# One loop over sixteen slots in place of sixteen unrolled copies, in a fallback search that VectorE jumps over

## The chip, the cores and the metric

The kernel runs on one core of a Trainium2 chip. The core has five engines, each with an instruction stream of its own: TensorE (PE in the profile, its weight loads PEld), VectorE (DVE), ScalarE (ACT), GpSimd (POOL) and SyncE (SP), which here issues the DMAs. The streams meet through semaphores. Names with a q behind them (DVEq, ACTq, PEldq, POOLq, SPq) are the sequencers of these engines, where register arithmetic, branches, semaphore instructions and DMA issues run; they aren't counted as busy time of the engine. The metric is the device time of one execution in microseconds (us); lower is better.

## What is computed

One transformer layer with adaptive layer norm, on x of 2 x 1024 tokens x 128 channels: sparse attention with 16 heads of 8 channels, then a feed-forward stage that routes each token to one of 8 experts and adds a shared expert. What matters here is the attention: in each row of scores the upper half is kept (the k-th largest score is a threshold), and of those only what reaches a fixed threshold.

```python
scores = einsum('bhqd,bhkd->bhqk', q, k) / sqrt(D)      # 32 (batch, head) pairs, 1024 x 1024 each
kth    = top_k(scores, S // 2)[0][..., -1:]             # per row, the 512th largest
keep   = (scores >= kth) & (scores >= clip(thr, 0, 1))
attn   = softmax(where(keep, scores, -inf))
out    = attn @ v                                       # then Wo, bo, gate, residual, feed-forward
```

## The kernel before

Three stages follow each other: `prepare` (loads, layer norm, q, k and v in three bf16 parts to DRAM), `attention`, and `feed_forward`. Only `attention` is touched.

`attention` is a software pipeline over 16 pairs of heads (`PAIRS`). Each turn i of it has 16 slots n, one tile of 128 rows x 1024 columns each (8 tiles for each of two heads). In slot n PE makes the scores of a tile of pair i (line 908, called A below), DVE copies them out of PSUM to `Sc` and takes the row maximum into a column of `M` (line 767), and ACT counts with a Sign pass how many scores lie above the fixed threshold (line 614). Rows of which too many do need their k-th largest score. They are gathered, their scores are made once more (`Ss`, lines 838 to 855), a threshold is stepped towards the k-th largest by ACT and POOL together (lines 523 to 533, 632) and settled by DVE (lines 721 to 731). That is the search, spread over the slots of turn i for pair i-1. At the same time the softmax of pair i-2 runs through the same slots, four slots late: PE makes its scores in two forms (W, line 920, and U, line 933), ACT takes the exponential of W (line 608), DVE zeroes it where U is negative (line 776, tile `E`), and PE multiplies with the values (line 803).

At the end of slot 15 of a turn stands the point that the change touches. DVE has written the thresholds of the pair to `Tt` (lines 735, 739) and a flag that is positive when for some row the stepping failed or too many rows were gathered (line 734). DVE and PE both read that flag into a register (lines 743, 876) and branch:

```python
                    flag = dve.value_load(T.flag[0:1, 0:1], min_val=0, max_val=P * 2)
                    with dve.If(flag > 0):
                        exhaustive(i)
                    with dve.Else():
                        dve.sem_inc(fb_copied, 2 * SLOTS)
                        dve.sem_inc(fb_chain, FBN)
                    dve.sem_inc(t_final, 1)
```

`exhaustive(i)` (line 658) finds all thresholds of the pair by 36 bisection steps for each of 16 tiles. It stands in the stream between the branch (line 744) and the two increments of `Else` (lines 747, 748). On `t_final` (line 749) wait POOL, which makes rows for the next matmuls of the softmax from `Tt` (line 574 on), and SP, which loads the copies of q and k for the next search (`KS` and `QS`, line 423). PE transposes POOL's rows in slot 0 of the next turn (line 895), and DVE copies them out (line 756). The next turn begins on DVE with line 699, a copy of `M`, and goes on with line 767 of slot 0.

`iterations` (line 377) writes turns 0, 1 and 2 out, runs turns 3 to 14 as a loop with the turn in a register (`Fori`, line 380, on every engine), and writes turns 15 to 18 out. So there are twelve turns of the loop and eleven jumps back to its head. The search, with the flag's branch, runs in turns 1 to 16: `exhaustive` is in DVE's program five times, for turns 1, 2, the loop, 15 and 16.

Of the kernel before, what the change touches and what calls it, by code (L numbers as in the profile page):

```python
# [8 lines left out]
ALU = mybir.AluOpType  # L9
# [8 lines left out]
SLOTS = 2 * QT  # L18
# [22 lines left out]
SLACK = 2.0 ** -21  # L41
BISECT = 36
# [298 lines left out]
def attention(nc, T, qk_aug):  # L341
# [26 lines left out]
    fb_ready, fb_copied, fb_chain = sem("fb_ready"), sem("fb_copied"), sem("fb_chain")  # L368
    settled = sem("settled")
    FBN = SLOTS * (2 + 5 * BISECT + 4)  # L370
# [48 lines left out]
    with nc.Block() as block:  # L419
# [221 lines left out]
        def _(dve):  # L641
            def done(ins, s, value):

                ins.then_inc(s, 1)
                dve.wait_ge(s, value)
# [10 lines left out]
                                  rl.unsqueeze(3).broadcast_to([P, 2, QT // 2, D]), ALU.mult).then_inc(o_done, 1)  # L656

            def exhaustive(i):

                m = [0]  # L660

                def flink(ins):
                    m[0] += 1
                    done(ins, fb_chain, (i - 1) * FBN + m[0])
                for n in range(SLOTS):
                    for hf in range(2):
                        dve.wait_ge(fb_ready, (i - 1) * 2 * SLOTS + 2 * n + hf + 1)
                        dve.tensor_copy(T.Ss[:, hf * 512:(hf + 1) * 512], T.pM[:, :]).then_inc(fb_copied, 1)
                    dve.wait_ge(fb_copied, (i - 1) * 2 * SLOTS + 2 * n + 2)
                    flink(dve.tensor_copy(T.lo[:, :], T.thrc[:, :]))  # L670
                    flink(dve.tensor_scalar(T.stp[:, :], T.Mp[:, n:n + 1], 0.0, 1.0, ALU.max, ALU.add))
                    dve.sem_inc(settled, 1)
                    with dve.Fori(0, BISECT) as r:
                        base = (i - 1) * FBN + n * (6 + 5 * BISECT) + 2 + 5 * r
                        done(dve.tensor_tensor(T.mid[:, :], T.lo[:, :], T.stp[:, :], ALU.add), fb_chain, base + 1)
                        done(dve.tensor_scalar(T.Wm[:, :], T.Ss[:, :], T.mid[:, 0:1], None, ALU.is_ge, ALU.add,
                                               accum_out=T.cf[:, :]), fb_chain, base + 2)
                        done(dve.scalar_tensor_tensor(T.mid[:, :], T.cf[:, :], KEEP - 0.5, T.stp[:, :], ALU.is_ge, ALU.mult),
                             fb_chain, base + 3)
                        done(dve.tensor_tensor(T.lo[:, :], T.lo[:, :], T.mid[:, :], ALU.add), fb_chain, base + 4)  # L680
                        done(dve.tensor_scalar(T.stp[:, :], T.stp[:, :], 0.5, None, ALU.mult), fb_chain, base + 5)
                        dve.sem_inc(settled, 1)
                    m[0] += 5 * BISECT
                    flink(dve.tensor_scalar(T.mid[:, :], T.Mp[:, n:n + 1], 0.0, -SLACK, ALU.max, ALU.mult))
                    flink(dve.tensor_tensor(T.lo[:, :], T.lo[:, :], T.mid[:, :], ALU.add))
                    flink(dve.tensor_tensor(T.Tt[:, n:n + 1], T.lo[:, :], T.thrc[:, :], ALU.max))
                    flink(dve.tensor_copy(T.cf[:, :], T.lo[:, :]))
                dve.sem_inc(settled, 1)
                assert m[0] == FBN, (m[0], FBN)

            def search(i, n, place):

# [47 lines left out]
                if at == (15, 2):  # L740
                    dve.wait_ge(t_ready, i)
                    dve.sem_inc(settled, 1)
# [7 lines that stand above are left out]
# [718 lines left out]
```

## Time and profile before

| | us |
|---|---|
| time, median of 3 runs | 1327.13 (1326.19 to 1328.14) |
| span of the profiled execution | 1328.3 |
| PE busy | 1008.1 |
| DVE busy | 853.4 |
| ACT busy | 752.0 |
| POOL busy | 273.2 |
| `prepare` and turn 0, about | 100 |
| attention from turn 1 on, about | 970 |
| `feed_forward`, about | 260 |

The profile is that of one execution. A line of the timeline gives the start and the duration in us, the engine, the line of the kernel, the operation, the tile written and those read, and, in brackets, how long the engine stood idle before and what ended that; "issue" means that it waited for nothing that the profile shows. In a list of waits stand the total, the number of times and the longest one. A row of a table of stretches holds the stretch and its length, then the busy time and the number of instructions of PE, PEld, DVE, ACT and POOL, then TensorE's granted clock, the share of DMA time and GB/s.

### The profile page before, as it was taken

Reading aid. Unit: us, or ns where it says so; the run is one execution under the profiler, and the core shown is the slowest. Engines: PE = TensorE matmul, PEld = TensorE weight load, DVE = VectorE, ACT = ScalarE, POOL = GpSimd, SP = SyncE. Lnnn points to the kernel's source line nnn. Section 1 sums busy time; section 2 is a strip of 40 time slices with the busy share of each in tenths; the row PEclk is TensorE's granted clock in tenths of the full one; section 3 lists DMA queues with packets and bytes.
Section 4 is the critical chain, followed back from the end, with each engine's and each line's share of the span. In section 5 each row is a group of like instructions: output and inputs, shape, how many; then the busy total and the mean of one; then the engine's idle time right before and its main releaser. Section 6 shows DMA issues by size and latency. Waiting matters only on the chain. (4 is left out here: it accounts for less than half of the span.)

```text
span 1328.3 us, 17779 instructions
## 1 busy us (share of the span) xinstructions
PE 1008.1 (76%) x4667; PEld 368.7 (28%) x4667; DVE 853.4 (64%) x1412; ACT 752.0 (57%) x1128; POOL 273.2 (21%) x1156
## 2 busy tenths in 40 slices
PE   3675678676767767685767676777887859999998
PEld 2421222122222222121222222222222224444443
DVE  5566678686868677586868686867865633434524
ACT  1567678584958576675858495857856422121210
POOL 3303232231313131322213131313222000000000
PEclk9865579697878787787969787878968868999999
DMA  4620101101010101010010101010110000000000
GB/s 159 236 94 27 40 31 32 36 20 37 27 38 18 38 19 45 28 28 28 27 37 23 32 27 38 18 43 19 31 33 14 11 0 1 0 8 8 1 8 8
DMA packets 35139, 45.52 MB, mean 34 GB/s; under 512 B 4553, under 2 KB 20050, under 8 KB 35026
## 3 DMA queue, kind: packets, MB, share of 16 engines
q1 hardware_dynamic: 35026, 44.45, 11.1%
q14 instruction: 95, 0.78, 0.2%
q8 instruction: 18, 0.29, 0.1%
HBM read 33.56 MB, written 10.49 MB: 33 GB/s over the span
## 5 line engine op out<-in xcount | busy, mean ns | idle before, releaser
L608 ACT ACTIVATE E<-ps 128x1024 f32<-128x1024 f32 x256 | 261.5, 1021 | 248.0 <-PE ps L920 246.8
L776 DVE SCALAR_TENSOR_TENSOR E<-ps,E 128x1024 f32<-128x1024 f32 x256 | 312.4, 1220 | 57.5 <-PE ps L933 51.4
L767 DVE TENSOR_SCALAR_CACHE_REDUCE Sc<-ps 128x1024 f32<-128x1024 f32 x256 | 311.4, 1220 | 38.3 <-PE ps L908 28.2
L908 PE MATMUL ps<-KA,QA 72*128 72x512 bf16 x512 | 195.0, 472 | 166.3 <-DVE Sc L767 117.8
L614 ACT ACTIVATE junk_a<-Sc,negthr 128x1024 bf16<-128x1024 f32 x256 | 292.8, 1145 | 19.4 <-DVE Sc L767 11.5
L920 PE MATMUL ps<-QB,KB 102*128 102x512 bf16 x512 | 183.6, 445 | 55.6 <-ACT E L608 53.4
L933 PE MATMUL ps<-QB,KB 99*128 99x512 bf16 x512 | 179.6, 437 | 12.3 <-DVE E L776 11.0
L803 PE MATMUL ps<-E,V 128*32 128x512 f32 x1024 | 176.0, 767 | 3.2 <-DVE E L776 3.2
L1240 PE MATMUL ps<-xe,wT 128*128 128x512 f32 x256 | 122.6, 624 | 0.1
L908 PEld LDWEIGHTS ps<-KA,QA 72*128 72x128 bf16 x512 | 34.6, 106 | 281.3 <-DVE Sc L767 170.5
L632 ACT ACTIVATE junk_a<-Ss,tc 128x1024 bf16<-128x1024 f32 x80 | 92.3, 1154 | 32.4 <-POOL tc L533 32.3
L920 PEld LDWEIGHTS ps<-QB,KB 102*128 102x128 bf16 x512 | 48.7, 111 | 163.8 <-ACT E L608 103.6
L699 DVE COPY Mp<-M 128x16 f32<-128x16 f32 x16 | 2.8, 175 | 120.8 <-issue 120.7
L933 PEld LDWEIGHTS ps<-QB,KB 99*128 99x128 bf16 x512 | 50.6, 107 | 105.5 <-DVE E L776 52.0
L1019 ACT ACTIVATE mask<-ps 128x512 bf16<-128x512 f32 x32 | 18.6, 595 | 105.6 <-PE ps L1212 105.6
L1109 DVE TENSOR_TENSOR xe<-hT,mask 128x512 f32<-128x512 f32 x32 | 21.8, 690 | 74.1 <-PE ps L1240 71.1
L1240 PEld LDWEIGHTS ps<-xe,wT 128*128 128x128 f32 x256 | 48.1, 197 | 56.2 <-issue 55.5
L527 POOL TENSOR_SCALAR nd<-sg 128x1 f32<-128x1 f32 x80 | 15.2, 190 | 201.8 <-ACT junk_a L632 201.8
L1278 PE MATMUL ps<-hm,wT 128*128 128x512 f32 x128 | 56.4, 594 | 0.0
L614 ACT ACTIVATION_READ_ACCUMULATOR junk_a<-Sc,negthr 128x1 f32 x256 | 50.2, 196 | 0.0
L803 PEld LDWEIGHTS ps<-E,V 128*32 128x32 f32 x1024 | 22.0, 118 | 73.4 <-issue 62.9
L815 PE MATMUL ps<-osel,Osb 128*128 128x18 f32 x256 | 32.4, 260 | 8.5 <-ACT Ss L625 7.8
(218 smaller groups left out, 1027.5 us busy)
## 6 DMA issues: line engine op xcount, KB each, us to landing
qk_aug<-qkT SPq DMA_DIRECT2D x24, 384.0 KB, 4.0
QA<-qk_aug SPq DMA_DIRECT2D x32, 144.0 KB
KA<-qk_aug SPq DMA_DIRECT2D x32, 144.0 KB
KS<-qk_aug SPq DMA_DIRECT2D x32, 144.0 KB
QS<-qk_aug SPq DMA_DIRECT2D x32, 144.0 KB
QB<-qk_aug SPq DMA_DIRECT2D x32, 144.0 KB
KB<-qk_aug SPq DMA_DIRECT2D x32, 144.0 KB
nat<-in_ffn_down SPq DMA_DIRECT2D x1, 1024.0 KB
```

The source lines that it names most:

```text
L608: act.activation(T.E[:, (n + 1) % 4, :], T.pW[:, :], ACT.Exp).then_inc(e_ready, 1)
L614: act.activation(T.junk_a[:, m % 4, :], T.Sc[:, m % 4, :], ACT.Sign, bias=T.negthr[:, 0:1], accum_out=T.cnt[:, m:m + 1]).then_inc(a_counte ...
L632: act.activation(T.junk_a2[:, :], T.Ss[:, :], ACT.Sign, bias=T.tc[:, k:k + 1], scale=-1.0, accum_out=T.sg[:, k:k + 1]).then_inc(step_c, 1)
L767: dve.tensor_scalar(T.Sc[:, n % 4, :], a_bank(i, n), 1.0, None, ALU.mult, ALU.max, accum_out=T.M[:, n:n + 1]).then_inc(a_copied, 1)
L776: dve.scalar_tensor_tensor(T.E[:, n % 4, :], u_bank(i, n), 0.0, T.E[:, n % 4, :], ALU.is_ge, ALU.mult).then_inc(p_ready, 1)
L803: last = nc.tensor.matmul(T.pO[g:g + VW, :], T.V32[:, e, 2 * k + par, :], T.E[:, (n - 2 + par) % 4, c * 512:(c + 1) * 512], start=(k == 0) ...
L815: last = nc.tensor.matmul(T.pM[:, o:o + 2 * (D + 1)], T.Osb[:, t * P:(t + 1) * P], T.osel[:, :, :].rearrange("p c d -> p (c d)"), start=Tr ...
L908: last = nc.tensor.matmul(a_bank(i, n)[:, c * 512:(c + 1) * 512], T.QA[0:KROWS, ea, ta * P:(ta + 1) * P], T.KA[0:KROWS, ea, c * 512:(c + 1 ...
L920: last = nc.tensor.matmul(T.pW[:, c * 512:(c + 1) * 512], T.KB[0:WROWS, e, t * P:(t + 1) * P], T.QB[0:WROWS, e, c * 512:(c + 1) * 512], st ...
L933: last = nc.tensor.matmul(u_bank(i, n)[:, c * 512:(c + 1) * 512], T.KB[0:UROWS, e, t * P:(t + 1) * P], T.QB[0:UROWS, e, c * 512:(c + 1) * ...
L1240: last = nc.tensor.matmul(ps[:, f * 512:(f + 1) * 512], wT[:, k, e, f, :], T.xe[:, e % 2, :], start=(e == 0), stop=(e == E - 1))
L1278: last = nc.tensor.matmul(T.pO[:, :], wT[:, 2, e, f, :], rhs, start=(e == 0 and f == 0), stop=(e == E and f == FB - 1))
```

## The change

In `exhaustive`, the Python loop that wrote the search of the 16 slots out one after the other becomes one hardware loop with the slot n in a register. Columns of `Mp` and `Tt` are addressed by that register (`bass.ds(n, 1)`), and the values that its waits compare with are worked out from i and n in registers. Two increments of a semaphore that nobody waits for (`settled`) are added inside the loop. Nothing outside `exhaustive` is changed; the work that it does when it runs is the same.

```diff
             def exhaustive(i):
-                m = [0]
-                def flink(ins):
-                    m[0] += 1
-                    done(ins, fb_chain, (i - 1) * FBN + m[0])
-                for n in range(SLOTS):
+                with dve.Fori(0, SLOTS) as n:
+                    copies = (i - 1) * 2 * SLOTS + 2 * n
+                    links = (i - 1) * FBN + n * (6 + 5 * BISECT)
                     for hf in range(2):
-                        dve.wait_ge(fb_ready, (i - 1) * 2 * SLOTS + 2 * n + hf + 1)
+                        dve.wait_ge(fb_ready, copies + hf + 1)
                         dve.tensor_copy(T.Ss[:, hf * 512:(hf + 1) * 512], T.pM[:, :]).then_inc(fb_copied, 1)
-                    dve.wait_ge(fb_copied, (i - 1) * 2 * SLOTS + 2 * n + 2)
-                    flink(dve.tensor_copy(T.lo[:, :], T.thrc[:, :]))
-                    flink(dve.tensor_scalar(T.stp[:, :], T.Mp[:, n:n + 1], 0.0, 1.0, ALU.max, ALU.add))
+                    dve.wait_ge(fb_copied, copies + 2)
+                    dve.sem_inc(settled, 1)
+                    done(dve.tensor_copy(T.lo[:, :], T.thrc[:, :]), fb_chain, links + 1)
+                    done(dve.tensor_scalar(T.stp[:, :], T.Mp[:, bass.ds(n, 1)], 0.0, 1.0, ALU.max, ALU.add), fb_chain, links + 2)
                     dve.sem_inc(settled, 1)
                     with dve.Fori(0, BISECT) as r:
-                        base = (i - 1) * FBN + n * (6 + 5 * BISECT) + 2 + 5 * r
+                        base = links + 2 + 5 * r
...
-                    m[0] += 5 * BISECT
-                    flink(dve.tensor_scalar(T.mid[:, :], T.Mp[:, n:n + 1], 0.0, -SLACK, ALU.max, ALU.mult))
-                    flink(dve.tensor_tensor(T.lo[:, :], T.lo[:, :], T.mid[:, :], ALU.add))
-                    flink(dve.tensor_tensor(T.Tt[:, n:n + 1], T.lo[:, :], T.thrc[:, :], ALU.max))
-                    flink(dve.tensor_copy(T.cf[:, :], T.lo[:, :]))
+                    rest = links + 2 + 5 * BISECT
+                    done(dve.tensor_scalar(T.mid[:, :], T.Mp[:, bass.ds(n, 1)], 0.0, -SLACK, ALU.max, ALU.mult), fb_chain, rest + 1)
+                    done(dve.tensor_tensor(T.lo[:, :], T.lo[:, :], T.mid[:, :], ALU.add), fb_chain, rest + 2)
+                    done(dve.tensor_tensor(T.Tt[:, bass.ds(n, 1)], T.lo[:, :], T.thrc[:, :], ALU.max), fb_chain, rest + 3)
+                    done(dve.tensor_copy(T.cf[:, :], T.lo[:, :]), fb_chain, rest + 4)
+                    dve.sem_inc(settled, 1)
                 dve.sem_inc(settled, 1)
```

## Rows read from the trace of the kernel before

**Rows 1.** Page, part 1: busy time, share of the span, instructions.
```profile
PE 1008.1 (76%) x4667; PEld 368.7 (28%) x4667; DVE 853.4 (64%) x1412; ACT 752.0 (57%) x1128; POOL 273.2 (21%) x1156
```

**Rows 2.** Waits of DVE: total, times, longest.
```profile
DVE Mp L699 <- issue: 120.7, 15, 9.9
DVE E L776 <- PE ps L933: 51.4, 69, 2.5
```

**Rows 3.** Stretches of one turn each, from line 767 of slot 0 to the next.
```profile
197.40:258.30 60.90, 43.97 (x240) 13.99 (x240) 44.42 (x68) 42.25 (x63) 16.18 (x71) 0.81 0.13 38
...
810.40:872.10 61.70, 45.40 (x239) 14.81 (x239) 44.48 (x68) 42.24 (x63) 15.45 (x67) 0.78 0.11 30
872.10:926.80 54.70, 42.81 (x238) 14.26 (x238) 44.42 (x68) 41.81 (x62) 13.14 (x57) 0.85 0.08 23
926.80:980.60 53.80, 42.83 (x237) 14.34 (x237) 44.40 (x69) 42.45 (x64) 15.17 (x66) 0.84 0.10 29
```

**Rows 4.** Timeline of DVE over a turn's end inside the loop.
```profile
369.72 1.22 DVE L776 SCALAR_TENSOR_TENSOR E<-ps,E 128x1024 f32<-128x1024 f32 x1
379.88 0.18 DVE L699 COPY Mp<-M 128x16 f32<-128x16 f32 x1 [8.95 <-issue]
380.29 1.22 DVE L767 TENSOR_SCALAR_CACHE_REDUCE Sc<-ps 128x1024 f32<-128x1024 f32 x1 [0.23 <-DVE Mp L699]
...
382.76 1.22 DVE L767 TENSOR_SCALAR_CACHE_REDUCE Sc<-ps 128x1024 f32<-128x1024 f32 x1
```

**Rows 5.** DVE's sequencer at the same end: duration (ns), first and last start (us).
```profile
L744 DVEq COMPARE_BRANCH  x1: 72/72/72, 370.6 to 370.6; - x1
L747 DVEq EVENT_SEMAPHORE  x1: 21/21/21, 373.4 to 373.4; - x1
L380 DVEq COMPARE_BRANCH  x1: 56/56/56, 373.7 to 373.7; - x1
L380 DVEq FUSED_REGOPS  x1: 51/51/51, 376.8 to 376.8; - x1
L698 DVEq ALU_OP  x1: 40/40/40, 379.8 to 379.8; - x1
```

**Rows 6.** The same of ACT's sequencer: loop branch and head.
```profile
L380 ACTq COMPARE_BRANCH  x1: 45/45/45, 368.5 to 368.5; - x1
L380 ACTq FUSED_REGOPS  x1: 59/59/59, 368.8 to 368.8; - x1
```

**Rows 7.** DMA queues in one turn, 380 to 441.6: packets, MB, share.
```profile
q14 instruction: 6, 0.05, 0.3%
```

**Rows 8.** Timeline at ends of turns without a jump back: turns 14, 2, 16.
```profile
922.28 1.22 DVE L776 SCALAR_TENSOR_TENSOR E<-ps,E 128x1024 f32<-128x1024 f32 x1
...
924.02 0.59 PE L908 MATMUL ps<-KA,QA 72*128 72x512 bf16 x2 [2.69 <-issue]
...
926.84 1.22 DVE L767 TENSOR_SCALAR_CACHE_REDUCE Sc<-ps 128x1024 f32<-128x1024 f32 x1
...
197.01 0.17 DVE L699 COPY Mp<-M 128x16 f32<-128x16 f32 x1 [4.91 <-issue]
...
1029.77 1.22 DVE L776 SCALAR_TENSOR_TENSOR E<-ps,E 128x1024 f32<-128x1024 f32 x1 [2.98 <-issue]
```

**Rows 9.** Timeline of PE at turns' ends inside the loop: 371 and 432.
```profile
371.68 0.60 PE L908 MATMUL ps<-KA,QA 72*128 72x512 bf16 x2 [2.97 <-issue]
...
373.17 1.94 PE L803 MATMUL ps<-E,V 128*32 128x512 f32 x8
...
432.57 1.03 PE L908 MATMUL ps<-KA,QA 72*128 72x512 bf16 x2 [2.85 <-issue]
```

**Rows 10.** Timeline: what waits for `t_final`, and who needs the loads.
```profile
373.78 0.28 POOL L574 TENSOR_SCALAR X<-Tt 128x16 f32<-128x16 f32 x1 [9.19 <-DVEq L749]
...
375.81 1.73 SPq L423 DMA_DIRECT2D QS<-qk_aug  x2
...
391.92 0.41 PE L852 MATMUL ps<-KS,Qc 72*64 72x512 bf16 x2
```

More of the change, by code:

```diff
@@ L682, in exhaustive @@
                         dve.sem_inc(settled, 1)
-                    m[0] += 5 * BISECT
-                    flink(dve.tensor_scalar(T.mid[:, :], T.Mp[:, n:n + 1], 0.0, -SLACK, ALU.max, ALU.mult))
-                    flink(dve.tensor_tensor(T.lo[:, :], T.lo[:, :], T.mid[:, :], ALU.add))
-                    flink(dve.tensor_tensor(T.Tt[:, n:n + 1], T.lo[:, :], T.thrc[:, :], ALU.max))
-                    flink(dve.tensor_copy(T.cf[:, :], T.lo[:, :]))
+                    rest = links + 2 + 5 * BISECT
[4 more added lines that the diff above has]
+                    dve.sem_inc(settled, 1)
                 dve.sem_inc(settled, 1)
-                assert m[0] == FBN, (m[0], FBN)
             def search(i, n, place):
```

## Prediction

> **What bounds the kernel now.** The first view is the page's table of busy time [rows 1]. No engine is busy more than 76%, so the time is made of waits as much as of work. The page's chain of waits reaches back only into the feed-forward stage, since the stages are divided by a barrier, and says nothing about attention, which takes most of the span. There the list of DVE's waits is the view to read [rows 2]. Its largest entry isn't a wait for another engine: 120.7 us in 15 pieces ahead of line 699, the first instruction of a turn, with "issue" as the releaser. DVE had nothing to wait for and yet issued nothing. The next entry is less than half of that.
>
> The table by turn shows what this is worth [rows 3]. The eleven turns of the loop that end in a jump back run from 197.4 to 872.1, which is 674.7 / 11 = 61.3 us each (the first and the last are shown). DVE is busy 44.4 of them, PE 44 to 45, ACT 42. Turn 14, the last of the loop, falls through at the loop's end; it has the same work on DVE (44.42 against 44.48) and takes 54.7. Turn 15, outside the loop, takes 53.8. So the place where a turn ends, not its slots, makes 7 us of difference.
>
> The timeline of one such end gives the pieces [rows 4]. The last tile of the turn is done on DVE at 369.72 + 1.22 = 370.94, and slot 0's first tile starts at 380.29: 9.35 us. The sequencer's own rows fill that gap [rows 5]. The flag's branch issues at 370.6 and the next instruction, in `Else`, at 373.4: 2.8. The jump back issues at 373.7 and the loop's head at 376.8: 3.1. The instruction behind the head comes at 379.8: 3.0 more. ACT jumps back in the same loop and stands at its head 0.3 later [rows 6], so a branch as such is cheap; what DVE waits for is code. In the same turn the instruction queue moves 6 packets, 0.05 MB, some 8 KB each [rows 7]. My reading: DVE branches over a body so long that target, loop head and the code behind the head are no longer held, and each is fetched anew, each turn.
>
> **The change part by part.** (1) The body that is jumped over shrinks. Line by line, one slot of `exhaustive` is about 30 instructions with its inner loop and its register steps; sixteen make some 500. As a loop it is one such copy, some 50 with the register work that n adds. The rest of a turn on DVE is 68 instructions of the engine [rows 3] and, by the code, about five waits or register steps for each of 16 slots: some 150. So the loop goes from about 650 instructions to about 200 (estimates, counted in the code). ACT's turn, 63 instructions [rows 3] and a similar dressing, jumps back in 0.3. I take DVE's three stops at ACT's price, 0.3 for each of two branches and nothing behind the head.
>
> The Trainium skill (Runtime: NRT & Kernel Launch, Instruction fetch mechanics) names branches out of the fetched window a reason why kernels prefer full unrolling. Taken alone that speaks against this change, which puts a loop where unrolled code stood, and would give no gain. The profile has no row of line 676, so the new loop's jumps never run here; rows 5 decide for the shorter code.
>
> (2) What replaces the stop. With 2.5 off the first branch, `t_final` comes 2.5 earlier, and line 699 would start some 0.7 after the last tile (370.6, then 0.3, the 0.3 from 373.4 to 373.7, 0.3, and 0.1 of issue). Then slot 0 is late for another reason: its scores. PE reads the same flag and starts A of slot 0 at 371.68, done 0.60 later [rows 9], 1.34 behind DVE's last tile. At the end of turn 14 it is done 1.1 behind it (924.02 + 0.59 against 922.28 + 1.22) [rows 8]. So DVE's gap becomes about 1.4. Two ways agree on the turn. Turns 14 and 15 still hold a gap of 926.84 - 923.50 = 3.34; with 1.4 in its place they would take 52.8 and 51.9, mean 52.4, which is 8.9 less than 61.3. The gaps inside the loop are 9.35 in rows 4 and 9.6 + 0.4 on average (eleven of the 15 pieces of rows 2), less 1.4: 8 to 8.6.
>
> (3) What the stop gave the others is lost. While DVE stood, PE did slot 0's A, W, U, the value products and the transposition of POOL's rows, so that slot 1 followed slot 0 by 382.76 - 380.29 = 2.47 [rows 4]. Without it, A of slot 1 is behind all of that. At the granted clock's lower level (1.2 GHz) A takes 1.03 instead of 0.60 and the products 1.94 [rows 9]: they end at 375.11, and with the transposition and 1.03 for A slot 1 starts near 376.5, which is 4.1 behind slot 0 (372.4) and 1.7 late. With the lower level already at slot 0, as at 432.57, it is up to 2.8. With the upper level nothing is lost: turn 15, after a short stop, shows a shorter turn, not a longer one. I take 1.2, between, since most of the turn's ends in the trace meet the lower level somewhere in slot 0. A turn of the loop then saves 8.9 - 1.2 = 7.7, bounds 6.1 and 8.9.
>
> (4) The five ends of a turn with the flag's branch and no jump back (turns 1, 2, 14, 15, 16) lose one fetch each; turn 2 also one at the loop's entry. The gaps are 3.34 and 4.9 and 2.98 [rows 8], with PE's A or U next in line after 1 to 2 us. For turns 1, 2, 14, 15 and 16 I put 2.4, 2.4, 1.5, 1.1 and 2.6 (turns 1 and 15 by the nearest, turn 14), together 10, bounds 5 and 13.
>
> (5) Nothing is added where the kernel runs. The register steps of n stand inside the branch that isn't taken, and `Else` is unchanged. If they were worked out ahead of the branch, 20 of them at 0.04 to 0.05 each [rows 5] would cost 1 us a turn, 16 in all; the diff puts them behind it, so I take 0.
>
> (6) What moves with `t_final`. POOL (line 574) and SP's four loads of `KS` and `QS` start with it [rows 10], 2.5 earlier, while their reader, line 852, comes some 8 us earlier. From the end of the last issue (375.81 + 1.73) to line 852 there were 14.4 us; there will be about 9. Only a load that needs more than 9 us would cost anything. POOL's short steps from line 574 to PE's transposition run beside A, W, U and the products (371.68 to 375.11, rows 9); whichever is last there lies within the bounds of (3). No further cost.
>
> The sum: 11 x 7.7 + 10 = 94.7 off the profiled 1328.3 gives 1233.6. That execution is 1.2 above the median of the runs, so the forecast is 1232. Its bounds: 11 x 8.9 + 13 = 111, and 4 more if the higher clock of turns 14 and 15 (0.84 to 0.85 against 0.78 to 0.81, rows 3) shortens all turns: 1212; and 11 x 6.1 + 5 = 72: 1255.
>
> **The rivals.** *The jump back still fetches.* The flag's jump becomes short, but the loop of some 200 instructions is still longer than what is held, or lies badly across its blocks. Then 2.8 of the 3.1 stays once a turn, and part of loss (3) goes, since PE gets a head start again: gap 1.4 + 2.8 = 4.2, turn 55.2, saving 6.1, 11 x 6.1 + 10 = 77: 1250. If the second fetch behind the head stays as well, gap 7.1, turn 58.1, 45 off: 1282. For it: 200 instructions are more than ACT's loop has. Against it: ACT runs a loop of over a hundred (63 of the engine and their waits) without a stop at the jump [rows 6].
>
> The Trainium skill, in the same section, has a window of two blocks of 16 KiB, 256 instructions each. The packets here are half of that [rows 7]; with two blocks of 8 KB this rival would hold and the time be 1250, with the page's size the forecast.
>
> *Slower than before.* With DVE's stop gone PE has no rest, and if the granted clock answered with its lower level for good, PE would become the bound. A turn's 45.4 us of PE at a mean clock of 0.78 are 63 us at 0.56, which is 1.9 over the present turn: 1327 + 11 x 1.9 = 1348. It decides from a mean clock of 0.58 downwards, where PE alone fills 61.3. Against it: the two turns with the short stop had the higher clock, 0.85 and 0.84 [rows 3].
>
> *It doesn't do what it says.* If the stops came from reading the flag or from the semaphores of `Else`, and not from distance, they would stay: 1327. Against it: the 2.8 lies behind the branch instruction, not behind the load ahead of it [rows 5].
>
> **How the numbers follow.** The forecast has 0.80, the jump back that fetches once 0.10, twice 0.04, no effect 0.03, slower 0.02; 0.01 is left for under 1212. The range is the forecast's own, 1212 to 1256, and the bounds of (3) and (4) make it; it takes in the first rival. Faster by over 0.2% (about what a measurement of this kernel can tell from no change) is the forecast and the first rival with both its times, 0.95; within 0.2% is 0.03; slower 0.02.
>
> **What would show it.** Right: behind line 744 the next row of DVE's sequencer comes within 0.4, behind line 380 too, the wait at line 699 drops from 120.7 to under 25, the instruction queue has no packets in a turn, the turns take 52 to 55, and slot 0 of DVE waits for line 908. Step (3) is wrong if slot 1 follows slot 0 by 2.5 as before, or by over 5. The first rival shows as 3 us behind line 380 with a packet or two a turn; the slower one as a clock under 0.6 in the turns. The forecast as a whole is wrong if a stop of over 2 us at line 744 stays.

## The result and the profile after

The changed kernel takes 1237.44 us (median, 1236.24 to 1239.2), the kernel before 1327.64 beside it on the same chip: ratio 0.93, interval 0.9258 to 0.9342. The forecast was 1232, its range 1212 to 1256. The profiled execution has a span of 1234.5 against 1328.3, so 93.8 us are to be found in the two traces.

The page's table of busy time and its row of the instruction queue, of the changed kernel:

```profile
PE 1008.6 (82%) x4667; PEld 372.6 (30%) x4667; DVE 852.8 (69%) x1412; ACT 750.6 (61%) x1128; POOL 272.5 (22%) x1156
...
q14 instruction: 20, 0.16, 0.0%
```

The work is what it was [rows 1]; only the span under it is shorter. The instruction queue moved 95 packets in the whole of the kernel before and moves 20 here; before, the three stops of rows 5 held 1, 2 and 1 of the turn's 6 packets (370.6 to 373.4, 373.7 to 376.8 and 376.8 to 379.8). DVE's waits (total, times, longest):

```profile
DVE Sc L764 <- PE ps L905: 62.6, 88, 6.2
DVE E L773 <- PE ps L930: 56.8, 87, 2.2
...
DVE junk_d L718 <- POOL tc L533: 25.9, 16, 5.4
...
DVE Mp L696 <- issue: 10.4, 15, 2.0
```

From line 699 on the lines stand three lower than before: 699 is 696, 767 is 764, 776 is 773, 908 is 905. The 120.7 us ahead of the first instruction of a turn [rows 2] are 10.4. In its place DVE waits more for PE: 62.6 for slot scores (28.2 before) and 56.8 against 51.4 for U. So 110 us less of standing bought 94 us. DVE's sequencer over one turn's end (duration in ns, first and last start in us):

```profile
L741 DVEq COMPARE_BRANCH  x1: 56/56/56, 297.0 to 297.0; - x1
L744 DVEq EVENT_SEMAPHORE  x1: 21/21/21, 297.2 to 297.2; - x1
L380 DVEq COMPARE_BRANCH  x1: 56/56/56, 297.6 to 297.6; - x1
L380 DVEq FUSED_REGOPS  x1: 51/51/51, 297.8 to 297.8; - x1
L695 DVEq ALU_OP  x1: 40/40/40, 297.9 to 297.9; - x1
```

The three stops of 2.8, 3.1 and 3.0 [rows 5] are 0.2, 0.2 and 0.1. The same end in the timeline, first DVE, then PE:

```profile
296.09 1.22 DVE L773 SCALAR_TENSOR_TENSOR E<-ps,E 128x1024 f32<-128x1024 f32 x1
298.01 0.17 DVE L696 COPY Mp<-M 128x16 f32<-128x16 f32 x1 [0.70 <-issue]
299.19 1.22 DVE L764 TENSOR_SCALAR_CACHE_REDUCE Sc<-ps 128x1024 f32<-128x1024 f32 x1 [1.01 <-PE ps L905]
...
303.89 1.23 DVE L764 TENSOR_SCALAR_CACHE_REDUCE Sc<-ps 128x1024 f32<-128x1024 f32 x1 [0.74 <-PE ps L905]
```

```profile
298.01 1.03 PE L905 MATMUL ps<-KA,QA 72*128 72x512 bf16 x2 [2.87 <-issue]
...
300.68 1.94 PE L800 MATMUL ps<-E,V 128*32 128x512 f32 x8
302.55 0.34 PE L892 MATMUL ps<-ident_b,RP 128*96 128x128 bf16 x1
302.68 1.06 PE L905 MATMUL ps<-KA,QA 72*128 72x512 bf16 x2
```

DVE's gap is 299.19 - 297.31 = 1.88, where it was 9.35 [rows 4], and what ends it is PE's A of slot 0. Slot 1 then follows slot 0 by 4.70 (2.47 before), because A of slot 1 stands behind W, U, the products and the transposition.

The table by turn, from slot 0 to slot 0, shows what the forecast did not have (columns as in rows 3):

```profile
246.40:299.19 52.79, 42.57 (x240) 14.07 (x239) 44.18 (x68) 42.13 (x63) 15.54 (x67) 0.86 0.12 34
299.19:355.75 56.56, 48.36 (x240) 15.87 (x239) 44.67 (x69) 42.24 (x63) 15.14 (x65) 0.74 0.11 32
355.75:408.44 52.69, 42.45 (x240) 14.10 (x239) 44.18 (x68) 42.13 (x63) 15.58 (x67) 0.86 0.12 34
```

The loop's turns go on in this alternation, 52.7 and 56.5 to 56.6. DVE and ACT do the same work in both; PE is busy 42.5 us at a granted clock of 0.86 in the one and 47.4 to 48.4 at 0.77 to 0.74 in the other. The long turn in steps of 4 us, the last slots of it:

```profile
332.00:336.00 4.00, 1.26 (x5) 0.44 (x6) 2.71 (x5) 4.00 (x7) 2.24 (x10) 0.80 0.00 0
336.00:340.00 4.00, 3.28 (x10) 0.64 (x12) 3.81 (x5) 3.90 (x7) 2.00 (x6) 0.50 0.00 0
340.00:344.00 4.00, 4.00 (x16) 1.31 (x9) 3.05 (x6) 2.35 (x4) 1.34 (x7) 0.50 0.25 74
344.00:348.00 4.00, 4.00 (x16) 2.07 (x17) 2.89 (x5) 2.14 (x4) 0.04 (x1) 0.50 0.00 0
348.00:352.00 4.00, 4.00 (x23) 1.21 (x23) 2.17 (x4) 1.38 (x3) 0.00 (x0) 0.50 0.00 0
```

PE stands most of 332 to 336, the clock falls to its lower level (1.2 GHz, 0.50), and then PE is busy all of 340 to 352 and DVE only a half to three quarters of it. In these slots PE is the bound.

Where the 93.8 us came from, by DVE's timelines of both kernels (turns 1, 2, 14, 15 and 16 are the ends of step 4). The 2.07 ahead of turn 1 aren't the change's: four other kernels below whose code there is that of before reach this slot after 98.3 to 98.9.

| stretch | before | after | less |
|---|---|---|---|
| up to slot 0 of turn 1 | 100.41 | 98.34 | 2.07 |
| turn 1 | 41.92 | 40.19 | 1.73 |
| turn 2 | 55.09 | 51.03 | 4.06 |
| turns 3 to 13, with a jump back | 674.70 | 603.12 | 71.58 |
| turn 14 | 54.72 | 52.44 | 2.28 |
| turn 15 | 53.80 | 51.61 | 2.19 |
| turn 16 | 49.13 | 40.87 | 8.26 |
| turns 17 and 18 | 39.81 | 36.75 | 3.06 |
| feed-forward | 258.75 | 260.19 | -1.44 |

### The profile page after: what moved, and what is told of

Its sections match the earlier page's. It is cut to its first block and busy times, and to the rows that moved or that the text cites. A ratio compares the mean times of both kernels' runs of the same rounds, so it can differ in the third digit from the quotient of the medians.

```text
span 1234.5 us, 17779 instructions
## 1 busy us (share of the span) xinstructions
PE 1008.6 (82%) x4667; PEld 372.6 (30%) x4667; DVE 852.8 (69%) x1412; ACT 750.6 (61%) x1128; POOL 272.5 (22%) x1156
## 5 line engine op out<-in xcount | busy, mean ns | idle before, releaser
L764 DVE TENSOR_SCALAR_CACHE_REDUCE Sc<-ps 128x1024 f32<-128x1024 f32 x256 | 311.1, 1219 | 68.7 <-PE ps L905 62.6
L773 DVE SCALAR_TENSOR_TENSOR E<-ps,E 128x1024 f32<-128x1024 f32 x256 | 312.3, 1220 | 59.5 <-PE ps L930 56.8
L1237 PEld LDWEIGHTS ps<-xe,wT 128*128 128x128 f32 x256 | 48.4, 198 | 56.5 <-issue 55.9
L812 PEld LDWEIGHTS ps<-osel,Osb 128*128 128x128 f32 x256 | 39.8, 228 | 18.3 <-issue 14.4
L812 PE MATMUL ps<-osel,Osb 128*128 128x18 f32 x256 | 38.1, 285 | 5.3 <-ACT Ss L625 4.4
```

The lines of the kernel that those rows point to most:

```text
L764: dve.tensor_scalar(T.Sc[:, n % 4, :], a_bank(i, n), 1.0, None, ALU.mult, ALU.max, accum_out=T.M[:, n:n + 1]).then_inc(a_copied, 1)
L773: dve.scalar_tensor_tensor(T.E[:, n % 4, :], u_bank(i, n), 0.0, T.E[:, n % 4, :], ALU.is_ge, ALU.mult).then_inc(p_ready, 1)
L812: last = nc.tensor.matmul(T.pM[:, o:o + 2 * (D + 1)], T.Osb[:, t * P:(t + 1) * P], T.osel[:, :, :].rearrange("p c d -> p (c d)"), start=Tr ...
L1237: last = nc.tensor.matmul(ps[:, f * 512:(f + 1) * 512], wT[:, k, e, f, :], T.xe[:, e % 2, :], start=(e == 0), stop=(e == E - 1))
```

## The experiments

### What makes DVE stop: length, content or position

Three kernels put increments of an unused semaphore into the branch that isn't taken, in the loop's copy of the short search alone. The count is 100, 230, 500, and 165 later; the loop of the changed kernel, counted in its program, is some 195 instructions, so these are some 295, 425, 695 and 360.

```diff
+                if not static(i):
+                    for _ in range(100):
+                        dve.sem_inc(settled, 1)
                 dve.sem_inc(settled, 1)
```

> The changed kernel with 100 instructions that never run (increments of a semaphore nobody waits for) behind the search loop, inside the flag's branch, in the copy of the register loop alone. A turn of DVE's loop grows from about 195 instructions to about 295. Theory (length of the code jumped over, against what the engine holds): if it holds some 400 to 500 instructions, no stop comes back, 1237; if it holds under 300, the jump back stops for about 3 us again in eleven turns, 1237 + 25 to 30. Rival (not length, but what the unrolled copies contain: 16 inner loops with their branches): 1237 here and in the two longer ones.

> The same with 230 instructions that never run, a turn of about 425. Theory: at the edge. With room for about 500, counting the block fetched ahead, the jump back stops again by about 3 us, gap of a turn from 1.6 to 4.5, about 1237 + 11 x 2 = 1260, or both branches stop, about 1280; with more room, 1237. Rival (content of the copies): 1237.

> The same with 500 instructions that never run, a turn of about 695, as long as before the change, but with one search loop in it. Theory: the flag's branch and the jump back stop again by 2.8 and 3.1 us in each turn of the loop. The third stop, behind the loop's head, comes back only if the head again stands last in a fetched block. With two stops a turn of some 58, 1237 + 11 x 3.5 = 1275; with three, a turn of 61.3, 1311. Rival (content of the copies): 1237.

> The changed kernel with 165 increments that never run inside the loop's branch, where 100 gave no stop and 230 gave two. The loop is then some 360 instructions long. Theory (a length between 295 and 425 decides, and all comes at once): either the time of the changed kernel, 1237 to 1242, or that of the longer ones, 1278 to 1284. Rival (the stops come one by one): one stop of some 3 us a turn, 1245 to 1262, with one to three packets of the instruction queue in a turn.

Measured: 100 gives 1239.89, 165 gives 1236.28, 230 gives 1283.76, 500 gives 1278.64 (a single time each, 1327.39 for the kernel before beside the first, third and fourth, 1330.96 beside that with 165). With 100 and 165 each of the two branches takes 0.3 (the flag's 0.5 in the loop's first turn), and from the loop's second turn on there are no packets of the instruction queue. DVE's sequencer with 230, then the instruction queue between 420 and 480 us of the same kernel:

```profile
L744 DVEq COMPARE_BRANCH  x1: 72/72/72, 366.2 to 366.2; - x1
L747 DVEq EVENT_SEMAPHORE  x1: 21/21/21, 368.9 to 368.9; - x1
L380 DVEq COMPARE_BRANCH  x1: 56/56/56, 369.3 to 369.3; - x1
L380 DVEq FUSED_REGOPS  x1: 51/51/51, 372.4 to 372.4; - x1
L698 DVEq ALU_OP  x1: 40/40/40, 372.5 to 372.5; - x1
```

```profile
q14 instruction: 5, 0.04, 0.2%
```

The stops of 2.7 and 3.1 are back, though none of the added instructions ever runs. With 500 it is the same two and the same 5 packets. So it is the length of the code and not what stands in it, both stops come together between some 360 and some 425 instructions, and beyond that more length costs nothing more. The rival in which they come one by one falls. The third stop, behind the head, did not come back even with a loop as long as that of the kernel before. (With 230, two early turns of the loop took 61.7 and 64.6 where 58 is usual, and with 500 none did, which is the side on which the two times differ. Why is open.)

The third stop was looked for in its position. Here the kernel before gets 40 increments that never run in the written-out search of turn 2, which lies ahead of the loop; the loop itself is untouched:

```diff
+                if static(i) and i == 2:
+                    for _ in range(40):
+                        dve.sem_inc(settled, 1)
                 assert m[0] == FBN, (m[0], FBN)
```

> The kernel before, with 40 increments of an unused semaphore that never run put into the search of turn 2, inside its branch. Nothing of the loop of turns 3 to 14 is changed: it has the same instructions and the same length, and only lies 40 instructions further along VectorE's program. Theory (two of the three stops come of the loop's length, the third of where the loop's head lies in a fetched block): the 3.0 us between the head (line 380) and line 698 go, the stops of 2.8 behind line 744 and of 3.1 behind line 380 stay, the gap goes from 9.4 to 10 down to 6.4 to 6.8, turns from 61.3 to 57.7 to 58.1; 1284 to 1295. Rival (the third stop belongs to the unrolled code or its length): all three stay, 1327.

Measured: 1288.62 against 1330.96, a single time each. Its sequencer (lines three higher than before) and one of its turns:

```profile
L747 DVEq COMPARE_BRANCH  x1: 72/72/72, 301.7 to 301.7; - x1
L750 DVEq EVENT_SEMAPHORE  x1: 21/21/21, 304.5 to 304.5; - x1
L380 DVEq COMPARE_BRANCH  x1: 56/56/56, 304.9 to 304.9; - x1
L380 DVEq FUSED_REGOPS  x1: 51/51/51, 308.2 to 308.2; - x1
L701 DVEq ALU_OP  x1: 40/40/40, 308.3 to 308.3; - x1
```

```profile
308.76:366.92 58.16, 43.83 (x239) 14.17 (x239) 44.44 (x68) 42.24 (x63) 15.42 (x67) 0.82 0.12 32
```

The 3.0 us between line 380 and the first line of the body [rows 5] are 0.1, the other two stops stand, and a turn takes 58.1 instead of 61.3. Forty instructions that never run made the kernel before 42 us faster. The third stop depends on where the loop lies.

### One half of the change at a time

`unrolled` is the search of the kernel before, `looped` the changed one; the first kernel has the loop only in the turns of the register loop, the second only in turns 1, 2, 15 and 16.

```diff
+                (unrolled if static(i) else looped)(i)
...
+                (looped if static(i) else unrolled)(i)
```

> Only the copy in the register loop (turns 3 to 14) has the new search loop; the four written out for turns 1, 2, 15 and 16 are unrolled as before. Theory: the loop's turns are as in the changed kernel, 54.6 on average, and the stops of about 2.5 behind the flag's branch come back at the ends of turns 1, 2, 15 and 16 alone; by step (4) of the prediction, less turn 14's 1.5, that is 8.5 of the gain: 1237 + 8.5 = 1246, between 1241 and 1249. If the length of the whole program counted rather than that of a turn, it would be nearer to the time before, 1300 and more.

> The other half of the change alone: the search is looped in the copies that are written out (turns 1, 2, 15, 16), and stays unrolled in the loop of turns 3 to 14. The register loop's copy alone gave 1249.94, 77.5 less than before; the whole change gives 90. If the two halves add up, this is 12 to 13 less than before: 1312 to 1317, with the ends of turns 1, 2, 15 and 16 at 1.2 to 3 and the turns of the loop at 61.3 as before. Rival (the halves do not add up, since a shorter program also lies otherwise in the fetched blocks, and the loop's own stops change): the loop's turns are 3 us off 61.3 either way, 36 more or less: 1280 or 1350.

Measured, a single time each: 1249.94 (1327.39 beside it) and 1276.3 (1330.46 beside it), 77.5 and 54.2 less; the whole change gives 90.2. The halves don't add up. In the second kernel the loop has the code of before, yet its gaps are 6.4 to 6.8, and from the loop's second turn on its turns take 57.2 to 58.1 where the kernel before has 61.3. DVE's sequencer at a jump back (line 731 is 698 of before):

```profile
L380 DVEq COMPARE_BRANCH  x1: 56/56/56, 361.6 to 361.6; - x1
L380 DVEq FUSED_REGOPS  x1: 51/51/51, 364.9 to 364.9; - x1
L731 DVEq ALU_OP  x1: 40/40/40, 365.0 to 365.0; - x1
```

The jump back stops for 3.3, and there is no third stop behind the head: the shorter code ahead of the loop moved it, as the 40 instructions did, and either half takes the third stop away. The first kernel does it without moving the head: its code ahead of the loop is that of the kernel before, and yet the row behind the head comes 0.2 later. So the place alone doesn't make the third stop, the loop must be long as well. Counted twice, this stop is some 11 x 3.3 = 36 us; 77.5 + 54.2 - 36 = 96, which is near the 90. The rival in the expectation held, on its faster side.

### Where the rest of the gain went: PE's stop at the flag

In the changed kernel PE stands up to 2.87 us at the flag and with that at A of slot 0. Its branch jumps over sixteen tiles written out too, but that is no fetch: line 874 branches at 297.02 and the next row, line 885, follows at 297.29. Some 1.1 us pass until DVE signals that the thresholds are there (296.2), the other 1.8 in reading the flag and in the two branches. Here PE reads the flag in slot 0 of the next turn, behind A, W, U and the products, in the changed kernel and in the kernel before:

```diff
-                if n == 15:
-                    pe.wait_ge(t_ready, i)
...
+            def fallback(i):
+                pe.wait_ge(t_ready, i)
...
                     if n == 0 and searches(i - 1):
+                        fallback(i - 1)
                         transpose_rows(i - 1)
```

> The changed kernel, and PE reads the flag later: its wait, load and branch move from the end of slot 15 to slot 0 of the next turn, behind A, W, U and the value products, ahead of the transposition of the rows. Theory: with the fetches gone, the next thing late at a turn's end is PE, which stands for about 2.9 us over the flag (298.01 in the changed kernel), and with that falls to the lower granted clock, which costs slots in every second turn. Without that stop DVE's gap goes from 1.4 to 1.9 down to about 0.9, slot 1 follows by 2.5 to 3, the clock of the turns rises from 0.74 to 0.86 to 0.85 or more, and the long turns of 56.6 go: turns of 51 to 52.5 in place of 54.6, about 1237 - 13 x 2.8 = 1200. Rival (DVE and POOL are the bound there, and PE's stop is covered): turns as they are, 1237 - 0 to 6.

> The same move of PE's flag in the kernel before, with the sixteen unrolled copies. Theory: PE's stop lies inside DVE's 9.4 us there and costs next to nothing, 1327 with 0 to 5 off for a higher clock. If PE's stop were worth as much there as in the changed kernel, the two would be independent, and this would gain some 35.

Measured: 1233.38 in the changed kernel, ratio 0.9267 (0.9247 to 0.9286), not to be told from the change's own 0.93; 1334.84, a single time, in the kernel before (1331.26 beside it). The move does what it says: DVE's gap is 1.0 at the loop's ends, slot 1 follows slot 0 by 3.2. But the loop's turns all come to 54.4 to 54.6 (the last, 54.1), the mean of the two kinds that the changed kernel has:

```profile
301.31:355.86 54.55, 47.16 (x240) 15.57 (x239) 44.49 (x68) 42.12 (x64) 15.43 (x67) 0.78 0.12 33
```

PE is busy 47.0 to 47.2 us (46.7 in the last) at a clock of 0.78 in each: the lower level, from slot 11 on, now comes in every turn. The theory that this stop makes the long turns falls.

### Where the clock falls: the wait in slot 10

In every turn DVE waits 1.2 to 1.4 us for POOL's last threshold (line 718, 25.9 us in all), PE stands with it, and the clock falls there, in the short turns as in the long ones. A short turn has PE's two stands of 2.29 and 1.57 us at 609.95 and 612.56; the long turn behind it has the same two:

```profile
663.53 0.60 PE L905 MATMUL ps<-KA,QA 72*128 72x512 bf16 x2 [2.28 <-DVE Sc L764]
666.15 1.03 PE L930 MATMUL ps<-QB,KB 99*128 99x512 bf16 x2 [1.58 <-DVE E L773]
```

What differs is what comes after them. The stretch from slot 12 to slot 15, the short turn first:

```profile
612.41:622.53 10.12, 9.97 (x53) 3.65 (x53) 8.88 (x17) 7.43 (x12) 1.57 (x8) 0.74 0.10 29
666.01:679.08 13.07, 12.93 (x50) 4.69 (x51) 9.18 (x18) 7.42 (x12) 1.56 (x8) 0.50 0.09 23
```

In the one the clock comes back, in the other it stays down, and that is 2.95 us. The kernel before has the stand of 2.29 in its turns too (before 356.33, say), and its clock comes back (U takes 0.60 again at 363.08). So the stand is where the clock falls; it doesn't tell what keeps it down in every second turn. These kernels put the count behind the copy of slot 11 and the pass after it behind the E of slot 11: the changed kernel with that alone, with the flag's move, and the kernel before with it.

```diff
-                if at == (10, 2):
+                if at == (11, 1):
...
-                if at == (11, 1):
+                if at == (11, 2):
```

> The changed kernel, with two steps of the search put later on VectorE: the count against the last threshold (line 718) stands behind the copy of slot 11 instead of behind the E of slot 10, and the pass after it (line 720) behind the E of slot 11. What it is for: in every turn of the changed kernel VectorE waits 1.2 to 1.4 us at line 718 for POOL's threshold, TensorE stands 2.29 and 1.58 us there, and its granted clock falls to 0.5 at that place. Theory (the stand of TensorE in slots 10 and 11 is what costs the clock in the slots after it, in every second turn): the wait at line 718 goes (25.9 us in 16), TensorE has no idle stretch of over 1 us in slots 10 and 11, the long turns of 56.5 become like the short ones and all come to 51 to 53; 1200 to 1212. Rival 1 (the wait goes, the clock falls somewhere else for as long): 1.2 less a turn at most, 53.4 to 54.6; 1220 to 1237. Rival 2 (POOL's threshold is only waited for at another place): turns as in the changed kernel, 1237.

> Both moves together: TensorE's flag in slot 0 of the next turn, and VectorE's count in slot 11. With the flag moved alone every turn took 54.6, with the clock at 0.5 from slot 10 on to the first slot of the next turn, in every turn. Theory (the stand in slots 10 and 11 makes the clock fall, and the flag's stop costs only where the clock is up): with neither stop the clock stays up over the turn's end, turns 50.5 to 52, 1185 to 1205, and less than with the count moved alone. Rival 1 (the clock falls somewhere anyway): turns 53.4 to 54.6, 1215 to 1234. Rival 2: the count's move does nothing, 1233.

> The kernel before with the same move of the count into slot 11, its sixteen unrolled copies kept. It tells whether the count's move is worth the same where VectorE's stops at the turn's end are still there. Theory: the wait of 1.2 goes, 16 x 1.2 = 20 less, 1308, and a few us more if slots 11 to 15 keep the upper clock, 1295 to 1310. Rival (the turn before is bound at its end by VectorE's fetches and elsewhere by TensorE's clock, so nothing comes of it): 1320 to 1328.

Measured: 1216.99, ratio 0.9123 (0.9078 to 0.9169), with the count moved alone, and 1203.85, ratio 0.906 (0.9009 to 0.911), with both moves, either of which is faster than the kernel before and the changed one; and 1353.42 in the kernel before (1330.46 beside it), slower, a single time. First DVE and PE at slots 10 and 11 of the changed kernel in a short turn, then in a turn of 51.9 with the count later:

```profile
279.68 1.28 DVE L718 TENSOR_SCALAR_CACHE_REDUCE junk_d<-Ss,tc 128x1024 bf16<-128x1024 f32 x1 [1.23 <-POOL tc L533]
...
282.17 0.60 PE L905 MATMUL ps<-KA,QA 72*128 72x512 bf16 x2 [2.29 <-DVE Sc L764]
...
284.79 1.03 PE L930 MATMUL ps<-QB,KB 99*128 99x512 bf16 x2 [1.58 <-DVE E L773]
```

```profile
279.08 1.23 DVE L764 TENSOR_SCALAR_CACHE_REDUCE Sc<-ps 128x1024 f32<-128x1024 f32 x1 [1.76 <-ACT junk_a L614]
...
280.37 0.61 PE L905 MATMUL ps<-KA,QA 72*128 72x512 bf16 x2 [1.45 <-DVE Sc L764]
...
282.71 0.71 PE L930 MATMUL ps<-QB,KB 99*128 99x512 bf16 x2 [1.30 <-DVE E L773]
```

DVE's wait did not go, it changed its cause: the copy of slot 11 now waits for ACT's count of an earlier slot, 34.0 us in all where there were 3.9. What did get shorter is PE's stand, 1.45 and 1.30 against 2.29 and 1.58, and the clock is higher on average; but three of the twelve turns still take 54.9 to 55.2 at 0.78. The loop's twelve turns of the changed kernel with the count later, of that with both moves, of the kernel before with the count later (eleven turns), and of the kernel before itself, one row each:

```profile
192.40:831.00 638.60, 526.58 (x2869) 169.03 (x2868) 530.81 (x817) 504.20 (x756) 184.45 (x795) 0.85 0.12 34
```

```profile
188.90:804.16 615.26, 516.48 (x2867) 166.24 (x2860) 528.37 (x816) 503.85 (x756) 184.00 (x792) 0.87 0.12 35
```

```profile
194.93:890.91 695.98, 530.11 (x2629) 169.33 (x2629) 490.65 (x749) 464.49 (x693) 171.18 (x731) 0.74 0.11 30
```

```profile
196.60:872.10 675.50, 489.18 (x2634) 158.63 (x2630) 489.11 (x749) 465.10 (x695) 171.03 (x733) 0.80 0.11 31
```

Mean turns are 53.2 at a clock of 0.85 and 51.3 at 0.87, where the changed kernel has 54.6 at 0.80. In the kernel before the same move ends in 63.3 at 0.74, where it had 61.3 at 0.80: DVE's stops at the turn's end stay as they were, PE's matmuls take 41 us longer. The flag's move, worth nothing alone, is by the medians worth some 13 with the count moved, but the two intervals overlap, and the traces are of the slowest of four executions of the one (1222.88) and the fastest of four of the other (1193.22), so how much it is worth stays open. An earlier A of slot 0 would count once the clock holds in more of slots 11 to 15; that is argued, not shown. Of the theory the direction holds for the first two kernels, and the time with both moves (1203.85) lies in its range. The first kernel lies between the theory's 1200 to 1212 and the first rival's 1220 to 1237, with neither the stands of over 1 us nor the long turns gone, and for the third the sign was wrong in its single run.

## Why the prediction was right, and where its sizes were off

**Step 1, the fetches.** Right in what goes: all three stops, the branches at ACT's price (0.2 to 0.3), no packets from the loop's second turn on. The added instructions show that the first two come from the length of what is jumped over, as the step said. The third comes only in part from it: it goes with the short loop at the old place, but also when the same long loop lies 40 instructions further, and the step had only the length. It went with both changes of length ahead of the loop that were run, so its 3.3 us a turn could have been had without the change. The Trainium skill (Runtime: NRT & Kernel Launch, Instruction fetch mechanics) has a taken branch out of the fetched window force a fetch, and the 2.7 to 3.4 us at branches that miss and the packets beside them agree with that. Its advice to unroll does not fit here: 230 never-run instructions in the loop cost 46 us. Its window of two blocks of 256 instructions would hold a loop of some 425 only if that started within the first 87 of a block (an estimate, 512 less 425); where it starts no run here shows, so that the loop of 425 fetches on both its branches doesn't decide against that window. Two blocks of the half, which the prediction read from the packets, would not hold 360, which runs without.

**Step 2, what comes next.** Right: the gap is 1.4 to 1.9 (1.4 forecast), ended by A of slot 0. The 0.5 on top are A at the lower level, 1.03 instead of 0.60, and the copy of line 696 starts 0.70 behind the last tile, as worked out.

**Step 3, what the stop gave PE.** This is the term that was mis-sized. Forecast were 7.7 us saved in a turn of the loop; measured are 71.58 / 11 = 6.5, still within the bounds of 6.1 and 8.9. It was priced as a delay in slots 0 and 1, and that delay is there (slot 1 follows by 3.8 to 4.7, the forecast had 4.1). But the short turns have it too (3.8 to 3.9, the long ones 4.7) and take 52.7, 8.6 less than before; the long ones, with 56.5 to 56.8, lie outside the 52 to 55 that the prediction gave as its sign. What costs is somewhere the step did not look: in every second turn the clock stays at its lower level through slots 11 to 15, and that turn saves 4.8. Of the 3.8 us between the two kinds 0.8 arise in slot 0 and 2.9 in slots 13 and 14. The working ended with PE's two forms of slot 0; it should have asked what the clock does in a whole turn that has less rest in it. The slower rival had that question, with PE as the bound at the lower level, and put it at 2 in 100 for all turns; it is the last third of every second turn. It begins where PE stands for DVE's wait in slot 10, but the short turns and the kernel before have the same stand; why the clock comes back there and stays down in every second turn here is open, and a clock held up by other means wasn't tried.

**Step 4, the five ends.** Too small: 10 forecast, bounds 5 and 13, measured 1.73 + 4.06 + 2.28 + 2.19 + 8.26 = 18.5, and 3.06 in the turns behind. With the loop alone the written-out copies turn out to be worth 12.5, where the step had 8.5 without turn 14. Turn 16 makes the difference (2.6 forecast). Before, its table of stretches had a clock of 0.76, after it has 0.87 (the first row is the kernel before):

```profile
980.64:1029.77 49.13, 39.14 (x211) 13.02 (x207) 26.13 (x35) 25.29 (x33) 13.54 (x61) 0.76 0.09 26
```

```profile
896.73:937.60 40.87, 33.30 (x211) 11.57 (x207) 26.15 (x36) 25.99 (x34) 13.52 (x60) 0.87 0.10 31
```

PE is busy 5.8 us less with the same 211 matmuls. Turns 17 and 18 have 1.00 where they had 0.91. That most of it isn't the fetch shows in the kernel with the loop alone: it has the code of before in turn 16 and takes 43.2 there, 5.9 less than before (and 57.2 in turn 15, 3.4 more). So the loop's term was 13 us too large and this one 12 too small, some 9 of them in turns 16 to 18: the sum of 94.7 is near the measured 93.8 by luck, by two errors that cancel, and TensorE's clock is the larger part of both.

**Steps 5 and 6.** Right. Nothing shows in the branch's place, and no wait for `KS` or `QS` has come in; the rows' tile is waited for at line 753, 9.3 us in 15, which lies within step 3.

**The rivals.** The jump back that fetches (1250, 1282) is near what the longer loops show, with 1283.76 and 1278.64 and two stops in a turn, though these are at the flag's branch and the jump back, where the rival's 1282 had the jump back and the head. It was wrong in its condition, since 195 instructions are held, and some 360 too. That the change does nothing falls with the sequencer's rows.

## What to carry to other kernels

Code that a loop jumps over counts towards its length: on DVE, loops of up to some 360 instructions ran here without a fetch, and longer ones stood 6 us at their two branches in every turn, so a fallback that hardly ever runs belongs in a compact loop. What that loop costs when it does run, no run here shows. Read the sequencer's rows behind each branch, and shift the code by a few dozen instructions before believing that a stop comes from what stands in it. When a stop of one engine goes, go through the whole turn for TensorE's granted clock: here turns with the same work differ by 3.8 us, 0.74 to 0.77 against 0.86, and most of that lies far from the place of the change.

## What the runs showed of the hardware that was not expected

- Behind a long loop's head another 3.0 us a turn can stand, by its position: 40 never-run instructions ahead of the loop took it away, 42 us in the kernel (a single run). A short loop at the same place didn't have it. Which positions do it is open.
- Both fetches at branches set in together between some 360 and 425 instructions; where in between is open.
- TensorE can stay at 0.50 while it is busy 4.00 of each 4 us, three times in a row (340 to 352), and so bind a turn whose mean clock is 0.74.
- Two kernels with different waits at the turn's end, one with turns of 52.7 and 56.55 and one with 54.6 throughout, have the same mean turn. Why is open, as is why the count's move went with a clock of 0.74 in the kernel before, in a single run.
